# All band products of a step in one block, and the first low part between the two softmax tops

**Profiler page.** One profiled execution on the slowest core, in us unless ns is written; L12 is line 12 of the kernel. 1 busy time (PEld: TensorE's weight loads), 2 busy tenths in 40 slices (PEclk: granted clock), 3 DMA queues, 4 the chain that ended last, 5 costly groups with the idle time before them and its releaser, 6 DMA issues. The chain is left out here.

```text
span 3074.7 us, 158542 instructions
## 1 busy us (share of the span) xinstructions
PE 2740.3 (89%) x64857; PEld 2476.0 (81%) x64857; DVE 2252.7 (73%) x3787; ACT 1480.3 (48%) x2220; POOL 1714.1 (56%) x2324
## 2 busy tenths in 40 slices
PE   7869999898999999899999899998889999959999
PEld 3368888887888888888888788888888888849998
DVE  9967777776777777677777677777677777738888
ACT  3445555554555555455555455555455555513332
POOL 2046666666666666666666666666666666620000
PEclk9989999999999999999999999999999999969999
DMA  6647777777677777677777777777777777737777
GB/s 233 222 135 213 217 219 219 218 217 218 198 220 223 219 217 223 200 220 218 218 216 216 199 224 217 217 220 214 209 215 223 220 217 217 215 109 209 220 220 200
DMA packets 629671, 650.83 MB, mean 212 GB/s; under 512 B 46560, under 2 KB 461220, under 8 KB 625064
## 3 DMA queue, kind: packets, MB, share of 16 engines
q1 hardware_dynamic: 553128, 602.74, 66.5%
q10 hardware_dynamic: 76032, 39.84, 5.3%
HBM read 188.34 MB, written 152.06 MB: 111 GB/s over the span
## 5 line engine op out<-in xcount | busy, mean ns | idle before, releaser
L668 PE MATMUL ps_v<-wv_h,xn 128*128 128x128 f16 x9216 | 913.6, 221 | 100.5 <-POOL xn L920 76.9
L702 PE MATMUL ps_y<-band,vt 117*64 117x45 f16 (+1 forms) x40960 | 873.2, 204 | 49.2 <-issue 47.0
L702 PEld LDWEIGHTS ps_y<-band,vt 117*64 117x64 f16 x40960 | 808.8, 117 | 116.3 <-issue 58.5
L770 ACT ACTIVATE v_s<-ps_v 128x768 f16<-128x768 f32 x768 | 619.5, 807 | 561.2 <-PE ps_v L668 559.8
L927 POOL TENSOR_TENSOR an<-e,ri 128x648 f32<-128x648 f32 x256 | 481.6, 1881 | 703.1 <-issue 549.3
L668 PEld LDWEIGHTS ps_v<-wv_h,xn 128*128 128x128 f16 x9216 | 740.8, 99 | 144.2 <-POOL xn L920 81.3
L668 PE MATMUL ps_v<-wv_l,xn 128*128 128x128 f16 x4608 | 821.6, 220 | 7.7 <-issue 7.7
L847 DVE TENSOR_TENSOR v_s<-ps_v,v_s 128x768 f16<-128x768 f32 x768 | 718.0, 948 | 91.0 <-ACT v_s L770 90.6
L820 DVE TENSOR_REDUCE mx<-ps_l 128x36 f32<-128x324 f32 x512 | 251.3, 491 | 319.4 <-PE ps_l L678 319.4
L668 PEld LDWEIGHTS ps_v<-wv_l,xn 128*128 128x128 f16 x4608 | 454.4, 99 | 29.4 <-issue 8.0
L902 POOL TENSOR_TENSOR a_s<-an,a_s 128x648 f16<-128x648 f32 x256 | 376.0, 1469 | 72.9 <-ACT a_s L802 71.0
(11 more groups left out here) (199 smaller groups left out, 3094.3 us busy)
## 6 DMA issues: line engine op xcount, KB each, us to landing
vt<-v_s SPq DMA_DIRECT2D x1024, 234.0 KB
a_scratch<-a_s SPq DMA_DIRECT2D x128, 648.0 KB, 5.8
vt<-v_s SPq DMA_DIRECT2D x256, 216.0 KB
band<-a_scratch SPq DMA_DIRECT2D x896, 50.6 KB
band<-a_scratch ACTq DMA_DIRECT2D x768, 50.6 KB
xc<-in_x SPq DMA_DIRECT2D x32, 1024.0 KB, 4.8
x_in<-in_x SPq DMA_DIRECT2D x256, 128.0 KB, 4.2
x_scratch<-x_s SPq DMA_DIRECT2D x256, 128.0 KB, 4.4
```

The costliest lines, as they stand in the source:

```text
L668: last = pe.matmul(ps_v[k][:, o:o + C], xn[:, a, row, TILES * dj:TILES * dj + W], wv[b][:, q * C:(q + 1) * C], start=n == 0, stop=n == 2)
L702: last = pe.matmul(o[:, col:col + hi - lo, r:r + 3], vt[0:KT, slot // 2, t, row, 64 * h:64 * h + 64], win[:, h, l, lo:hi, :], start=tile = ...
L770: act.activation(vp[:, :, :, 0, :], ps_v[(u + g) % 2][:, 0:768].rearrange("p (q h d) -> p q h d", q=3, d=HD), ACT.Copy).then_inc(vhi_done, 1)
```

**Old kernel.**

| what | before |
|---|---|
| time, median of 3 | 3064.74 us |
| the profiled execution's own time | 3076.44 us |
| its span | 3074.7 us |
| TensorE busy with matmuls | 2740.3 us (89%) |
| VectorE busy | 2252.7 us (73%) |
| GpSimd busy | 1714.1 us (56%) |
| ScalarE busy | 1480.3 us (48%) |
| TensorE idle ahead of `values` L668, for `xn` L920 | 76.9 us |
| TensorE idle ahead of the projection L717, for `y_s` L879 | 57.2 us |
| mean granted TensorE clock, share of full speed | 0.976 |

**Computes.**

```python
x = x + _L0_conv_ref(_gn(x), w_qkv, w_v, w_proj)   # layer 0
x = x + _L1_conv_ref(_gn(x), gamma, beta, W)       # layer 1: 3x3 convolution of signs

def _csa(x, w_qkv, w_v, w_proj):                   # layer 0; K = 3, K2 = 9, HEADS = 4, hd = 32
    att = jnp.einsum('bhwc,oc->bhwo', x, w_qkv)
    att = att.reshape(B, N, HEADS, K2, K2).transpose(0, 2, 1, 3, 4)
    att = jax.nn.softmax(att * scale, axis=-1)
    patches = jnp.stack([xp[:, di:di + H, dj:dj + W, :] for di in range(K) for dj in range(K)], axis=3)
    v = jnp.einsum('pij,bnpj->bnpi', w_v, patches.reshape(B, N, K2, Cc))
    v = v.reshape(B, N, K2, HEADS, hd).transpose(0, 3, 1, 2, 4)
    out = jnp.einsum('bhnpq,bhnqd->bhnpd', att, v)
    ...
    for di in range(K):
        for dj in range(K):
            acc = acc.at[:, :, di:di + H, dj:dj + W].add(out[:, :, p])
            p += 1
    y = acc[:, :, PAD:PAD + H, PAD:PAD + W].transpose(0, 2, 3, 1)
    return jnp.einsum('bhwc,oc->bhwo', y, w_proj)
```

**Patch.** On TensorE the bands of a step, which stood in two blocks of 80 products around the third values group and the transposes, become one block of 160 behind them. On ScalarE the exponential stands ahead of the band loads, and of the six loads four are issued ahead of the third high part and two behind it. The store of x1 goes from SyncE's queue to the end of ScalarE's step. On VectorE the first low part of the values stands between the two softmax tops, and the second behind the residual sum. On GpSimd the operations keep their cyclic order; the place where a step begins in it moves.

```diff
--- before.py
+++ after.py
@@ -631,14 +631,8 @@
                                 load_values(i, u)
                             if u % 2 == 1 and valid(i, u, -2):
                                 load_bands(i, u)
-                            if valid(i, u, -6):
-                                slot, it = place(i, u, -6)
-                                sp.wait_ge(x1_done, s - 5)
-                                sp.dma_start(x1_d[bass.ds(2 * s - 12, 2)].rearrange("r w c -> w r c"), x1_s[:, slot]).then_inc(s_st[slot], 16)
 
                         run_steps(sp, step)
-                        for k in range(4):
-                            sp.wait_ge(s_st[k], 16 * IT)
 
                     @block.tensor
                     def _(pe):
@@ -678,7 +672,7 @@
                                 last = pe.matmul(ps_l[:, 0:LOG], xn[:, a, row, TILES:TILES + W], wq[b][:], start=n == 0, stop=n == 2)
                             last.then_inc(l_done, 1)
 
-                        CUTS = (0, 10, 2 * TILES)
+                        CUTS = (0, 2 * TILES)
 
                         def bands(i, u, part):
                             slot, it = place(i, u, -4)
@@ -727,14 +721,12 @@
                             if valid(i, u, 0):
                                 logits(i, u, 1)
                                 values(i, u, 1)
-                            if valid(i, u, -4):
-                                bands(i, u, 0)
                             if valid(i, u, 0):
                                 values(i, u, 2)
                             if valid(i, u, 2):
                                 transposes(i, u)
                             if valid(i, u, -4):
-                                bands(i, u, 1)
+                                bands(i, u, 0)
 
                         for i in FRONT:
                             for u in range(4):
@@ -751,12 +743,12 @@
 
                     @block.scalar
                     def _(act):
-                        def load_bands(i, u):
+                        def load_bands(i, u, cut):
                             slot, it = place(i, u, -2)
                             half = slot // 2
                             act.wait_ge(s_wa[half], 16 * (it + 1))
                             av = a_d[half].rearrange("(j t) (q c) -> j q t c", j=JT, q=K2)
-                            for j in range(1, JT, 2):
+                            for j in range(1, JT, 2)[cut]:
                                 act.dma_start(band[K2 * j:K2 * (j + 1), half, :, j:j + 3, :].rearrange("q t m c -> q t (m c)"),
                                              av[j]).then_inc(s_ra[half], 16)
 
@@ -775,19 +767,20 @@
                             if valid(i, u, 0):
                                 values_hi(i, u, 0)
                                 values_hi(i, u, 1)
-                            if u % 2 == 1 and valid(i, u, -2):
-                                after(act, y_done, least(i, s - 4))
-                                load_bands(i, u)
-                            if valid(i, u, 0):
                                 act.wait_ge(d_done, 2 * s + 2)
                                 ep = e[:, u % 2].rearrange("p r x q -> p (r x q)")
                                 act.activation(ep, ep, ACT.Exp, scale=exp_scale[:, 0:1]).then_inc(e_done, 1)
+                            if u % 2 == 1 and valid(i, u, -2):
+                                after(act, y_done, least(i, s - 4))
+                                load_bands(i, u, slice(0, 4))
                             if valid(i, u, 2):
                                 slot, it = place(i, u, 2)
                                 act.wait_ge(s_xl[slot], 16 * (it + 1))
                                 after(act, x1_done, s - 5)
                             if valid(i, u, 0):
                                 values_hi(i, u, 2)
+                            if u % 2 == 1 and valid(i, u, -2):
+                                load_bands(i, u, slice(4, 6))
                             if valid(i, u, 2):
                                 act.activation(x_keep[:, bass.ds(it % XR, 1), slot].rearrange("p a r c -> p (a r c)"),
                                                x_in[:, slot].rearrange("p r c -> p (r c)"), ACT.Copy).then_inc(keep_done, 1)
@@ -806,7 +799,14 @@
                                 act.activation(carry[:, u % 2].rearrange("p a (r w) -> p a r w", r=2),
                                                ps_y[:].rearrange("p a (w r) -> p a r w", w=W)[:, :, 2:4, :], ACT.Copy).then_inc(carry_done, 1)
 
+                            if valid(i, u, -6):
+                                slot, it = place(i, u, -6)
+                                act.wait_ge(x1_done, s - 5)
+                                act.dma_start(x1_d[bass.ds(2 * s - 12, 2)].rearrange("r w c -> w r c"), x1_s[:, slot]).then_inc(s_st[slot], 16)
+
                         run_steps(act, step)
+                        for k in range(4):
+                            act.wait_ge(s_st[k], 16 * IT)
 
                     @block.vector
                     def _(dve):
@@ -857,9 +857,8 @@
                                     dve.tensor_scalar(gn_now[:, k:k + 1], par[:, bass.ds(img, 1)], 1.0, None, ALU.mult).then_inc(g_done, 1)
                             if valid(i, u, 0):
                                 softmax_top(i, u, 0)
+                                values_lo(i, u, 0)
                                 softmax_top(i, u, 1)
-                                values_lo(i, u, 0)
-                                values_lo(i, u, 1)
                             if valid(i, u, -6):
                                 slot, it = place(i, u, -6)
                                 dve.wait_ge(z_done, s - 5)
@@ -868,6 +867,8 @@
                                 after(dve, stat_done, s - 9)
                                 dve.tensor_tensor(x1_s[:, slot].rearrange("p r c -> p (r c)"), ps_m[:, 0:256],
                                                   x_keep[:, bass.ds(it % XR, 1), slot].rearrange("p a r c -> p (a r c)"), ALU.add).then_inc(x1_done, 1)
+                            if valid(i, u, 0):
+                                values_lo(i, u, 1)
                             if valid(i, u, 0):
                                 softmax_sum(i, u)
                                 values_lo(i, u, 2)
@@ -891,35 +892,10 @@
                     def _(pool):
                         def step(i, u):
                             s = 4 * i + u
-                            if valid(i, u, 1):
-                                slot, it = place(i, u, 1)
-                                rows = xn[:, :, 2 * slot:2 * slot + 2]
-                                xv = xf[:]
-                                pool.wait_ge(xf_done, s + 2)
-                                after(pool, v_done, 3 * s - 5)
-                            if valid(i, u, -1):
-                                pool.wait_ge(ahi_done, s)
-                                pool.tensor_tensor(a_rows((u - 1) % 4, 1), an[:].rearrange("p r q (j c) -> p r (q j) c", c=DH),
-                                                   a_rows((u - 1) % 4, 0), ALU.subtract).then_inc(alo_done, 1)
-                            if valid(i, u, 1):
-                                pool.tensor_copy(rows[:, 0, :, TILES:TILES + W], xv).then_inc(xhi_done, 1)
-                                pool.wait_ge(xhi_done, s + 2)
-                                pool.tensor_tensor(rows[:, 1, :, TILES:TILES + W], xv, rows[:, 0, :, TILES:TILES + W],
-                                                   ALU.subtract).then_inc(xlo_done, 1)
-                                pool.wait_ge(xlo_done, s + 2)
                             if valid(i, u, -7):
                                 slot, it = place(i, u, -7)
                                 img = it // IPI
-                                pool.wait_ge(x1_done, s - 6)
-                                after(pool, stat_done, s - 7)
-                                x1p = x1_s[:, slot].rearrange("p r c -> p (r c)")
-                                sum_p, sq_p = (t[:, bass.ds(img, 1), :].rearrange("p a c -> p (a c)") for t in (acc_sum, acc_sq))
-                                pool.tensor_tensor(x1_sq[:], x1p, x1p, ALU.mult).then_inc(sq_done, 1)
-                            if valid(i, u, 1):
-                                pool.tensor_copy(rows[:, :, :, 0:TILES - 1], rows[:, :, :, W + 1:W + TILES]).then_inc(ends_done, 1)
-                                pool.tensor_copy(rows[:, :, :, W + TILES + 1:XW], rows[:, :, :, TILES:2 * TILES - 1]).then_inc(ends_done, 1)
-                            if valid(i, u, -7):
-                                pool.tensor_tensor(sum_p, sum_p, x1p, ALU.add).then_inc(sq_done, 1)
+                                sq_p = acc_sq[:, bass.ds(img, 1), :].rearrange("p a c -> p (a c)")
                                 pool.wait_ge(sq_done, 2 * (s - 6))
                             if valid(i, u, 0):
                                 pool.wait_ge(r_done, s + 1)
@@ -929,6 +905,35 @@
```

(29 more changed lines are left out.)

**Outcome.** The edit cost 3.4% of the run time.

The changed kernel takes 3172.69 us, the median of 4 runs (3156.68 to 3185.53), beside 3067.28 us for the kernel before: 1.0337 times as long, with a 95% interval of 1.03 to 1.0374. That is 105 us more.

A forecast was written before the change was run, and what follows sets the result against it. The prediction took TensorE's work plus its wait for the third values group's padded rows, behind the softmax loop, as the bound. A step of 9.4 us against 9.3, over 256 steps, gave about 25 us slower: 3,090 us, range 3,005 to 3,175.

The forecast's parts named there:

- TensorE is busy for most of a step: On TensorE: busy for most of a step; still waits for the third `values` group's padded rows, about 67 us in 98 waits.
- The exponential ahead of the DMA issues: On ScalarE: exponential before band-load issues makes the chain from the second softmax top near 11.1 us, instead of 12.4 and 11.1.
- TensorE's work is a constant 8.5 us a step: On TensorE: about 8.5 us of work in a step, so the third group's wait sets the step at 9.4 us.
- The lost cover: Third `values` group: begins 0.85 us after the softmax top instead of 2.48 us, and so waits 0.9 us in every step.
- The step was 9.3 us before: Whole step: 9.3 us before the change, read from 1006.61 to 1015.95, against 9.4 us after.
- the prediction's equation: Third group's wait w on TensorE: 0.85 + 8.5 + w + w = 11.1, giving w 0.9 us and a step of 9.4 us.
- The store on ScalarE: The x1 store stands ahead of the next step's first `values_hi` on ScalarE: an estimated 0 to 0.3 us more.
- The sum, 25 us slower: Whole kernel: 0.1 us more in each of 256 steps, about 25 us slower; slower by over 1% had chance 0.43.
- The way to the other side, 2,990 us: Odd steps' delay caused all waits and low parts come earlier: padded-rows wait mostly goes; faster by over 1% had chance 0.27.

**Why the prediction named the side and missed the size.**

**The main cause.** The change made the kernel 105 us slower because all 160 band products of a step stand in one piece behind the third values group. With the bands alone split into two blocks again, the first ahead of that group, and all other moves kept, the kernel took 3051.41 us, 0.9946 times the kernel before.

What grew most in the long block is time in which TensorE has no instructions. A band product starts every 19 ns at full clock and takes two instructions, a weight load and a product, so a block of 160 uses 320 instructions in 3.1 us. They arrive in transfers of 16 KB, 256 instructions each: a kernel with 40,960 fewer of TensorE's instructions had 160 fewer of them. Places where TensorE stood still inside a block lie multiples of 256 instruction records apart, each stall ended a median 1.4 us after such a transfer had landed, and a transfer began a median 1.95 us after the boundary before it had been passed. The stalls grew from 63 with 42 us to 134 with 170 us. With only the four transposes, 0.6 us of TensorE work, put between the halves of the block, they were 91 with 95 us, and the kernel took 3126.68 us instead of 3172.69. With half of the products of the block left out, and a wait of 1.4 us a step ahead of the third group, there was no stall inside it.

A second part is the cover that the third group lost. Of two kernels with blocks of 80, the one with both blocks behind that group took 3126.68 us and the one with the first ahead of it 3051.41 us, with 95 and 76 us of stalls and 105.6 and 1.0 us of waits for the padded rows. How the 105 us divide between the two parts was not shown.

The time from each TensorE product's start to the next, summed over the records of 400 to 2600 us and divided by the steps in them, shows where a step grew (us per step; the values row includes the change from and to bands; the last two kernels are the two with blocks of 80 just named, the faster first):

| from start to start | before | after | bands split again | transposes between the halves |
|---|---|---|---|---|
| inside the bands | 3.18 | 3.71 | 3.35 | 3.43 |
| inside the values and into the third group | 3.62 | 3.66 | 3.65 | 3.76 |
| from values to the projection | 0.33 | 0.08 | 0.07 | 0.07 |
| all else | 2.78 | 2.89 | 2.79 | 2.92 |
| step | 9.91 | 10.33 | 9.87 | 10.18 |

Times 256 steps, the second column less the first gives +136 us in the bands, +10 us at the values, -64 us ahead of the projection and +28 us elsewhere: 110 us, beside a measured 105 us.

Point by point:

- *TensorE is busy for most of a step, and what it waits for is the third values group's padded rows.* It was the largest wait that a semaphore ended, 67 us in 300 to 2600 us, beside 48.9 us of the projection for the fold. But the kernel before already had 39.5 us of waits of 300 to 2600 us ahead of its band products that no semaphore ended, and the prediction passed over them. They grew most, to 148.7 us.
- *The exponential ahead of the DMA issues shortens the loop over the softmax.* Right: ScalarE's idle time ahead of the exponential went from 257.1 us to 5.5 us, and in a step with band loads GpSimd's `an` started 4.07 us after the second top (1007.76 to 1011.83), where it had been 5.9 us.
- *TensorE's work is a constant 8.5 us a step, so the step grows only by the third group's wait.* This is the step that failed. Time inside the bands was put at what their products take, and the stalls of a block of 160 at nothing: they made it 3.71 us a step, from 3.18, +0.53 us beside a forecast of +0.1 us for the whole step, which grew by 0.42 us.
- *The lost cover makes the third group wait 0.9 us in every step.* This term was about twice too large. The wait ahead of the group rose from 67 to 95 us over some 230 steps, so from 0.3 to 0.4 us in a step, and the values' share of a step rose by 0.04 us. A reading of it, not tested by itself: the stalls in the bands lengthened the step in its place, and that gave the padded rows more time. It fits the kernel with half of the bands left out, which has less TensorE work in a step and no stalls in the block, and where this wait is 350.7 us, 1.4 us a step.
- *The step was 9.3 us before.* That, like the 8.5 us, is one step's. Over 400 to 2600 us the mean step was 9.91 us, and TensorE was busy for about 9.0 us of it. With 9.0 us the prediction's equation gives a wait of 0.6 us and a step of 9.6 us, which is shorter than the step before. So that the sum came out on the slower side owes something to luck.
- *What was left out of the sum: the fold.* The third values group no longer has the bands ahead of it, and VectorE now stands idle until the bands end (66.6 us of such waits before, 371.1 us after, in 300 to 2600 us). So the fold follows at once, and the projection stopped waiting for `y_s` (62.7 us idle ahead of it before, 11.0 us after).
- *The store on ScalarE adds up to 0.3 us a step.* Not seen: with it and all other moves in place and the bands split, the kernel was faster than before by 0.5%. Its own share was not measured.
- *The sum, 25 us slower.* The side was right, but for a reason that carries the smaller part of it in the changed kernel's step. The missing term is the bands', 0.53 us a step, a part of which the fold gives back (0.25 us).
- *The way to the other side, 2,990 us.* It needed the wait for the padded rows to go. It does go when the bands are split again (1.0 us in 300 to 2600 us), and even then the time is 3051 us; the bands there wait 41.7 us for their loads, and 89.4 us without a semaphore.

The Trainium skill, "Runtime: NRT & Kernel Launch", Instruction fetch mechanics, says that instructions are refilled in blocks of 16 KiB, 256 instructions each, and the trace agrees in both numbers (packets of 16,384 bytes, stalls multiples of 256 apart, 160 packets for 40,960 instructions). The same section says that fetching is hidden since instructions are dispatched more slowly than the memory fills. Here the measurement decides against that for small products in a row: 170 us of stalls after the change, and 42 us before it.

Half clock took its part. TensorE spent 142 us of the pipeline at 1.2 GHz, from 63 us, and 28 of the 34 low stretches began during or right behind a stall of over 1.5 us inside the block; with the transposes inside the block it was 88 us. In such a stretch the products of the projection, which come after the block, start every 213 ns instead of every 112 ns, and those of the values every 107 ns instead of every 56 ns. From these distances and the count of products of values, logits and projection that started at half clock, an estimated 30 us more of the changed kernel's time went into it than before; that lies in the table's rows and isn't to be added to them.

What stays open: why an instruction transfer begins now 0.6 us and now 4 us after the boundary before it has been passed. The longest stalls follow late begins. The store's and the low part's own shares were not taken apart, and neither was the price of the lost cover without the stalls: two blocks of 80 with the first one behind the projection took 3183.71 us with only 10 us of stalls inside blocks, but the early block waited for the copy of the previous block's result (96.8 us), and with the whole block ahead of the third group the kernel took 3282.56 us, with 129.4 us of waits of the projection for the fold. So fewer stalls alone don't make a faster kernel.

**What to carry to other kernels.**

Look for idle time in the middle of a run of small products that is put down to "issue" and that no wait in the program explains: here it depended on how many instructions followed each other at full pace, and on the pauses between. Keep dense stretches of small products short, and put slower products with few instructions between them; 0.6 us of transposes in the middle of a block was worth 46 us here. When taking cover from one wait, check as well what the covering work does when it stands in one piece.

**What the runs showed of the hardware.**

- A stall inside a dense block ended 2.2 to 2.8 us after the begin of a 16 KB instruction transfer in the changed kernel, though the packet itself takes about 1 us (median 0.98 us). In the kernel before and in four variants with other orders of the bands the median is 2.36 to 2.43 us.
- The transfers ran one ahead: of the 367 boundaries of 256 instructions counted off in the changed kernel, none was passed earlier than 2.18 us after its packet began, and the packet began a median 1.95 us (0.6 to 4.0 us in nine cases of ten) after the boundary before.
- Stalls got longer with the place in the block: none in the first 40 of 160 products, 1.07 us in the mean from 80 to 120, 1.44 us behind 120.
- A stall of 2.79 us inside a block that was otherwise dense came right before a stretch in which the granted clock read 0.50.
